# Bias of the depth-64 projections as a bf16 product on TensorE, in a graph kernel

### What is the reference?

```python
def _sage_conv(x, src, dst, Wl, Wr, b):
    agg = jax.ops.segment_sum(x[src], dst, num_segments=N)
    cnt = jax.ops.segment_sum(jnp.ones((src.shape[0],), x.dtype), dst, num_segments=N)
    mean = agg / jnp.maximum(cnt, 1.0)[:, None]
    return mean @ Wl.T + b + x @ Wr.T

h = jnp.maximum(_layernorm(x, axis=-1), 0.0)
# x = x + conv2(relu(conv1(h)))
x = x + _L0_gnn_ref(h, edge_index, L0_gnn_W1l, L0_gnn_W1r, L0_gnn_b1, L0_gnn_W2l, L0_gnn_W2r, L0_gnn_b2)
h = jnp.maximum(_layernorm(x, axis=-1), 0.0)
# per edge: relu([h[src], h[dst], edge_attr] @ W1 + b1) @ W2 + b2, then the mean over src
x = x + _L1_gnn_ref(h, edge_attr_64, src, dst, L1_gnn_W1, L1_gnn_b1, L1_gnn_W2, L1_gnn_b2)
```

### Which lines change?

`project` gets the bias. At the start of each depth-64 projection VectorE splits it into three bf16 rows (`make_bias`), and each product of a pair of windows is followed by a second matmul into the same PSUM columns: three rows of ones against the three bias rows (zeros for the first 64 columns of each window). ScalarE copies the kept half from PSUM to `own` (conv1_in and edge_in) in place of VectorE's addition. In conv2_in VectorE still adds the kept half to x, and GpSimd's addition over all of x is gone. VectorE's subtraction now signals ScalarE and TensorE by a semaphore of its own.

```diff
--- before.py
+++ after.py
@@ -470,7 +470,7 @@
             dve.tensor_scalar(k.shift_to[:], offset_i[:], k.part_no[:, 0:1], None, ALU.add)
 
 
-def project(nc, k, name, depth, weights, feed, relu, table, keep, steps=False, out=None, resident=False):
+def project(nc, k, name, depth, weights, feed, relu, table, keep, steps=False, out=None, resident=False, bias=None, own_part=None):
 
 
 
@@ -481,13 +481,16 @@
         turns, across = (GW // 2 + 1, P) if paired else (GW, depth)
         stage, h_t = pair(o.tmp, "stage", [P, 2 * turns if paired else GW, depth]), pair(o.tmp, "h_t", [across, turns, P])
         both_w, w_landed = (o.tmp("both_w", [P, 2, cols]), o.sem("w_landed")) if paired else (None, None)
+        if paired:
+            bias_left, bias_parts, bias_rows = o.tmp("bias_left", [PARTS, D]), o.tmp("bias_parts", [PARTS, PARTS, D], BF16), o.tmp("bias_rows", [PARTS, 2, 2, D], BF16)
+            bias_step, bias_made = o.sems("bias_step", "bias_made")
         split = resident or table is not None
         if not resident:
             rows = pair(o.tmp, "rows", [P, GW, PARTS, D], BF16) if split else pair(o.tmp, "rows", [P, GW, D])
         left = pair(o.tmp, "left", [P, GW, D]) if split else (None, None)
         turn_ps, rows_ps = pair(o.psum, "turn_ps", [P, turns if paired else GW + 1, P]), pair(o.psum, "rows_ps", [P, GW + 1, P])
         staged, turned, h_t_ready, product, kept = o.sems("staged", "turned", "h_t_ready", "product", "kept")
-        first_ready, second_ready, rows_ready = o.sems("first_ready", "second_ready", "rows_ready") if split else (None, None, None)
+        first_ready, left_made, second_ready, rows_ready = o.sems("first_ready", "left_made", "second_ready", "rows_ready") if split else (None, None, None, None)
         step = o.sem("step") if steps else None
         stored = pair(o.sem, "stored") if table is not None or not resident else None
         if resident:
@@ -531,18 +534,38 @@
                     return
 
                 dve.wait_ge(first_ready, g + 1)
-                dve.tensor_tensor(left[h][:], rows_ps[h][:, 0:GW, 0:D], rows_of(g, h)[:, :, 0, :], ALU.subtract)
-                keep(dve, rows_ps[h][:, 0:GW, D:cols], g, None, step).then_inc(kept, 1)
+                dve.tensor_tensor(left[h][:], rows_ps[h][:, 0:GW, 0:D], rows_of(g, h)[:, :, 0, :], ALU.subtract).then_inc(left_made, 1)
+                if own_part is None:
+                    keep(dve, rows_ps[h][:, 0:GW, D:cols], g, None, step).then_inc(kept, 1)
 
             def third_part(g, h, used, n):
                 dve.wait_ge(second_ready, g + 1)
                 dve.tensor_tensor(rows_of(g, h)[:, :, 2, :], left[h][:], rows_of(g, h)[:, :, 1, :], ALU.subtract).then_inc(rows_ready, 1)
+
+            def make_bias():
+
+                rest = bias[0:PARTS, :]
+                for i in range(PARTS):
+                    link(dve, dve.tensor_copy(bias_parts[:, i, :], rest), bias_step, 2 * i + 2)
+                    if i < PARTS - 1:
+                        link(dve, dve.tensor_tensor(bias_left[:], rest, bias_parts[:, i, :], ALU.subtract), bias_step, 2 * i + 3)
+                        rest = bias_left[:]
+                for i in range(PARTS):
+                    to = bias_rows[:, 0, 1, :]
+                    if i == 0:
+                        made = dve.tensor_scalar(to, bias_parts[:, i, :], k.ident[0:PARTS, i:i + 1], None, ALU.mult)
+                    else:
+                        made = dve.scalar_tensor_tensor(to, bias_parts[:, i, :], k.ident[0:PARTS, i:i + 1], to, ALU.mult, ALU.add)
+                    link(dve, made, bias_step, 2 * PARTS + 1 + i)
+                dve.tensor_copy(bias_rows[:, 1, 1, :], bias_rows[:, 0, 1, :]).then_inc(bias_made, 1)
 
             if paired:
                 dve.memset(both_w[0:D, 1, :], 0.0)
                 dve.memset(both_w[D:P, 0, :], 0.0)
                 for s in stage:
                     dve.memset(s[:, GW, :], 0.0)
+                link(dve, dve.memset(bias_rows[:], 0.0), bias_step, 1)
+                make_bias()
             if not split:
                 staggered(dve, (put, 0), (take, 2))
             else:
@@ -564,13 +587,16 @@
                 pe.wait_ge(h_t_ready, g + 1)
                 if n == 0 and paired:
                     pe.wait_ge(w_landed, 32 * len(weights))
+                    pe.wait_ge(bias_made, 1)
                 if n >= 2:
 
-                    pe.wait_ge(kept, g - 1)
+                    pe.wait_ge(kept if own_part is None else left_made, g - 1)
                 for i in range(turns):
                     if paired:
                         m = min(2, GW - 2 * i)
-                        mm = pe.matmul(rows_ps[h][:, 2 * i:2 * i + m, :], h_t[h][:, i, :], both_w[:, 0:m, :], start=True, stop=True)
+                        to = rows_ps[h][:, 2 * i:2 * i + m, :]
+                        pe.matmul(to, h_t[h][:, i, :], both_w[:, 0:m, :], start=True, stop=False)
+                        mm = pe.matmul(to, k.ones_b[0:PARTS, :], bias_rows[:, 0:m].rearrange("i m c d -> i m (c d)"), start=False, stop=True)
                     else:
                         mm = pe.matmul(rows_ps[h][:, i, 0:cols], h_t[h][:, i, :], weights[:], start=True, stop=True)
                 mm.then_inc(product, 1)
@@ -591,11 +617,15 @@
                 if n >= 2 and not resident:
 
                     act.wait_ge(stored[h], 16 * used)
-                act.copy(rows_of(g, h)[:, :, 0, :], rows_ps[h][:, 0:GW, 0:D]).then_inc(first_ready, 1)
+                last = act.copy(rows_of(g, h)[:, :, 0, :], rows_ps[h][:, 0:GW, 0:D])
+                if own_part is not None:
+
+                    last = act.copy(own_part[:, group(g), :], rows_ps[h][:, 0:GW, D:cols])
+                last.then_inc(first_ready, 1)
 
             def second_part(g, h, used, n):
 
-                act.wait_ge(kept, g + 1)
+                act.wait_ge(left_made, g + 1)
                 act.copy(rows_of(g, h)[:, :, 1, :], left[h][:]).then_inc(second_ready, 1)
 
             if not split:
@@ -977,8 +1007,6 @@
                 for h in range(2):
                     fetch(2 * i + h, h, MANY)
             fetch(NB - 1, (NB - 1) % 2, MANY)
-            if not sorting:
-                pool.tensor_tensor(k.x[:], k.x[:], wide(k.conv_b[1][:], 1, [P, WINDOWS, D]), ALU.add)
 
         @block.tensor
         def _(pe):
@@ -1799,11 +1827,6 @@
 
             return dve.scalar_tensor_tensor(stage[:], k.centred[:, group(g), :], 0.0, wide(k.rstd[:, group(g)], 2, shape), ALU.max, ALU.mult)
 
-        def keep_own(bias):
-            def keep(dve, part, g, rows, step):
-                return dve.tensor_tensor(k.own[:, group(g), :], part, wide(bias[:], 1, shape), ALU.add)
-            return keep
-
         def feed_mean(dve, stage, g, step):
 
             link(dve, dve.tensor_tensor(stage[:], acc[:, group(g), 0:D], wide(k.inv_count[:, group(g)], 2, shape), ALU.mult), step, g + 1)
@@ -1826,17 +1849,17 @@
             with nc.sbuf_tensor("centred", [P, WINDOWS, D], F32) as k.centred:
                 setup(nc, k, io)
 
-                project(nc, k, "conv1_in", D, [(slice(0, 2 * D), k.conv_w[0])], feed_norm, False, k.parts_table, keep_own(k.conv_b[0]), resident=True)
+                project(nc, k, "conv1_in", D, [(slice(0, 2 * D), k.conv_w[0])], feed_norm, False, k.parts_table, None, resident=True, bias=k.conv_b[0], own_part=k.own)
             conv(nc, k, "conv1", True)
             add_missed(nc, k, "missed1", io, k.parts_table, D1, False)
 
-            project(nc, k, "conv2_in", D, [(slice(0, 2 * D), k.conv_w[1])], feed_mean, True, k.parts_table, keep_x, steps=True, resident=True)
+            project(nc, k, "conv2_in", D, [(slice(0, 2 * D), k.conv_w[1])], feed_mean, True, k.parts_table, keep_x, steps=True, resident=True, bias=k.conv_b[1])
             conv(nc, k, "conv2", False)
             add_missed(nc, k, "missed2", io, k.parts_table, D, False)
             with nc.sbuf_tensor("centred2", [P, WINDOWS, D], F32) as k.centred:
                 second_norm(nc, k, acc)
                 k.own = acc[:].rearrange("p w d -> p (w d)")[:, 0:WINDOWS * D].rearrange("p (w d) -> p w d", d=D)
-                project(nc, k, "edge_in", D, [(slice((1 - i) * D, (2 - i) * D), io["L1_gnn_W1"][i * D:(i + 1) * D, :]) for i in range(2)], feed_norm, False, k.b_table, keep_own(k.edge_b1))
+                project(nc, k, "edge_in", D, [(slice((1 - i) * D, (2 - i) * D), io["L1_gnn_W1"][i * D:(i + 1) * D, :]) for i in range(2)], feed_norm, False, k.b_table, None, bias=k.edge_b1, own_part=k.own)
         sum_edges(nc, k, io["edge_attr_64"])
         add_missed(nc, k, "missed3", io, k.parts_table, D1, True)
```

### What did one profiled run look like?

The page is one execution under the profiler, slowest core; times in us unless marked ns, Lnnn a source line. Parts: engine busy times, 40 slices in busy tenths (PEclk is TensorE's granted clock), DMA queues, the critical chain, the costliest instruction groups (busy, mean ns, idle before and its releaser), DMA issues. The chain is left out here.

```text
span 4434.0 us, 173059 instructions
## 1 busy us (share of the span) xinstructions
PE 3736.1 (84%) x64703; PEld 3569.6 (81%) x64703; DVE 3795.7 (86%) x6757; ACT 1915.1 (43%) x4426; POOL 2992.5 (67%) x2761
## 2 busy tenths in 40 slices
PE   3799999999978999999477888888888878888866
PEld 3688888888868999999467878888878777888766
DVE  7799999999987888888848888888888888888887
ACT  3455555555545666666343332332333232333222
POOL 1677777777735666666437777777777777777760
PEclk9899999999999999999768999999999999999999
DMA  5233333333326554555145555555555555555542
GB/s 105 68 83 83 83 85 83 83 82 83 84 71 170 119 118 117 118 117 119 36 112 162 171 172 168 155 161 162 166 172 172 159 159 159 163 172 172 168 137 58
DMA packets 481195, 557.21 MB, mean 126 GB/s; under 512 B 180611, under 2 KB 437874, under 8 KB 480871
## 3 DMA queue, kind: packets, MB, share of 16 engines
q1 hardware_dynamic: 395782, 451.91, 36.3%
q0 software_dynamic: 84032, 103.47, 10.1%
q10 hardware_dynamic: 1266, 0.31, 0.0%
HBM read 478.48 MB, written 76.90 MB: 125 GB/s over the span
## 5 line engine op out<-in xcount | busy, mean ns | idle before, releaser
L1358 POOL DMA_INDIRECT sorted_edges<-edge_rows,edge_index x1566 | 1556.8, 994 | 564.5 <-issue 475.3
L969 POOL DMA_INDIRECT conv_got<-parts_table,conv_index x1060 | 1342.4, 1266 | 473.5 <-issue 235.9
L1081 ACT CAST conv_rows<-conv_rows_ps 128x384 bf16<-128x384 f32 x2226 | 1018.6, 458 | 685.9 <-PE conv_rows_ps L995 669.6
L995 PE MATMUL conv_rows_ps<-parts,conv_hot_t 128*128 128x192 bf16 x8268 | 1053.3, 247 | 81.7 <-DVE conv_hot_t L1147 81.7
L1012 PE MATMUL conv_sums<-conv_rows,conv_hot_d 128*128 128x193 bf16 (+1 forms) x8268 | 1056.0, 248 | 1.5 <-DMA conv_got<-parts_table,conv_index 1.5
L995 PEld LDWEIGHTS conv_rows_ps<-parts,conv_hot_t 128*128 128x128 bf16 x8268 | 697.9, 98 | 104.4 <-issue 53.8
L1419 PE MATMUL edge_sums<-edge_parts,edge_hot 128*128 128x64 bf16 (+1 forms) x15582 | 605.4, 201 | 205.9 <-DVE acc L1579 203.5
L1419 PEld LDWEIGHTS edge_sums<-edge_parts,edge_hot 128*128 128x128 bf16 x15582 | 565.6, 103 | 225.9 <-DVE acc L1579 170.1
L1012 PEld LDWEIGHTS conv_sums<-conv_rows,conv_hot_d 128*128 128x128 bf16 x8268 | 722.2, 98 | 3.0 <-DMA conv_got<-parts_table,conv_index 2.1
L1147 DVE TENSOR_SCALAR conv_hot_t<-conv_slot_row,node_of 128x768 bf16<-128x768 bf16 (+1 forms) x1484 | 553.0, 414 | 29.1 <-PE conv_rows_ps L995 25.0
L1387 PE MATMUL edge_rows_ps<-edge_attr_w,edge_attr_t 128*128 128x64 f32 x3132 | 427.1, 291 | 175.3 <-ACT edge_rows L1456 175.1
(11 more groups left out here) (189 smaller groups left out, 4379.1 us busy)
## 6 DMA issues: line engine op xcount, KB each, us to landing
edge_slot_row<-slot_rows SPq DMA_DIRECT2D x371, 224.0 KB
edge_edges<-sorted_edges SPq DMA_DIRECT2D x371, 224.0 KB
conv_slot_row<-slot_rows SPq DMA_DIRECT2D x424, 192.0 KB, 3.0
conv_slot_row<-slot_rows SPq DMA_DIRECT2D x318, 160.0 KB
edge_dst_row<-dst_rows SPq DMA_DIRECT2D x261, 192.0 KB
edge_attr<-in_edge_attr SPq DMA_DIRECT2D x260, 192.0 KB
sorted_edges<-edge_rows,edge_index POOLq DMA_INDIRECT x1566
conv_got<-parts_table,conv_index POOLq DMA_INDIRECT x1060
```

What stands on the lines that cost most here:

```text
L969: pool.indirect_dma_start(got[g][:, f, 0:PARTS * D], None, k.parts_table, bass.IndirectOffsetOnAxis(ap=index[h][:, g, at:at + 1], axis=0)) ...
L995: mm = pe.matmul(rows_ps[(bs * h + i) % banks][:, at:at + PARTS * D], hot_t[home[g]][:, v, u * P:(u + 1) * P], k.parts[:, 2 * (GU * g + u) ...
L1081: act.copy(rows[i % bufs][:, 0:n, 0:PARTS * D], rows_ps[(bs * h + i) % banks][:, 0:n * PARTS * D].rearrange("p (u d) -> p u d", u=n)).then ...
L1358: pool.indirect_dma_start(k.sorted, bass.IndirectOffsetOnAxis(ap=index[h][0:used, at:at + 1], axis=0), rows[j][0:used, t, :], None).then_i ...
```

### How fast was the old version?

| what | value |
|---|---|
| time, median of 3 (lowest to highest) | 4454.81 us (4432.99 to 4456.44) |
| profiled execution: time, span | 4435.72 us, 4434.0 us |
| busy share: PE, DVE, ACT, POOL | 84%, 86%, 43%, 67% |
| mean granted TensorE clock | 0.941 |
| GpSimd's addition to x (L981) | 1 instruction, 13.42 us, starts at 2142.7 us |
| VectorE's bf16 one-hot (L1147) | 1484 instructions, mean 414 ns |
| bias additions of VectorE (L1804), first to last start | conv1_in 76.7 to 110.1 us, edge_in 2224.5 to 2263.6 us, 14 each, median 614 and 615 ns |
| addition to x of VectorE (L1813), first to last start | conv2_in 1304.0 to 1340.6 us, 14, median 612 ns |

### Faster or slower?

The kernel now needs 1.2% more time.

| | median, us | lowest to highest, us |
|---|---|---|
| before | 4431.66 | 4427.38 to 4458.23 |
| with the change | 4494.72 | 4455.6 to 4541.75 |

The ratio is 1.0116, with a 95% interval of 1.0088 to 1.0144: slower by about 1.2%. This ratio is not the quotient of the two medians (1.0142), since it leaves out the executions more than 1.5% above the fastest of their kernel, four of the 16 with the change. The new kernel's times also spread over 86 us, against 31 us before. The forecast of 4442 us (4418 to 4454) missed, on the side it held least likely.

A forecast was written before the change was run, and what follows sets the result against it. It took VectorE, stalled during GpSimd's addition to x, to bound the second conv's end, and VectorE to be busiest in the loops. Terms -13.5 + 7 - 3 gave about -10 us: 4442 us predicted, range 4418 to 4454.

The forecast's parts named there:

- The starting point: Whole kernel: three times before spread over 23 us; 4444 us if the new median falls alike, 4424 at the low end.
- GpSimd's addition to all of x holds VectorE up for 13.5 us: End of second conv: VectorE's one-hot pair, 14.38 us beside GpSimd's addition, takes about 0.8 without it; 13.5 us back.
- The making of the bias rows costs 2.3 us ahead of each projection, 7 us in all: Ahead of each projection's first stage: memset and nine dependent VectorE operations, some 2.3 us, three times 7 us.
- The loops gain 3 us: Projection loops: TensorE becomes the bound near 2.5 us; conv1_in gains 1 us, conv2_in 1 to 2, edge_in about nothing.
- the sum: Whole kernel: -13.5 + 7 - 3, about -10 us, or 0.2%.
- The rival: TensorE in 42 groups: alternating fp32 and bf16 products cost 1 us more each, 40 us lost, 4485 us; slower: chance 0.05.
- ScalarE takes over one of VectorE's operations: Projection loops, per group: VectorE loses one operation of 0.61 us, ScalarE gains about 0.5 us.

### Why was the prediction wrong?

The kernel became 1.2% slower (ratio 1.0116, 1.0088 to 1.0144; medians 4494.72 and 4431.66 us) because each bias product has 3 rows and stands between products of 128 rows: at every such step TensorE waits before the next weight load, four times in a group and in both directions (0.65 and 0.22 us at granted clock 0.50, 0.33 us at the full clock), and with these gaps its clock also stays at the lower level for most of two of the three depth-64 projections (0.50 for 41 us of conv2_in). With the same products spread over all 128 rows, 125 of them zeros, the kernel took 4425.65 us (ratio 0.9981, 0.9955 to 1.0007).

Step by step, where a group is seven windows of rows, 14 groups in each of the three projections:

- **The starting point.** The forecast of 4442 us counted from 4454.81 us, the median of three executions, took 10 us off and allowed for a median that falls a little lower. Over 16 executions the kernel before has 4431.66 us, 23 us less, so 4442 us stood above it from the start. The measured change is +63 us by the medians where -10 us was forecast.

- **GpSimd's addition to all of x holds VectorE up for 13.5 us.** Right. The second conv shrank from 823.8 to 810.1 us. With that addition alone left out of the kernel before, it took 809.8 us, the kernel 4417.94 us against 4431.22 us, and the longest one-hot instruction 0.64 us in place of 14.08. In the kernel before, VectorE's pair of one-hot instructions ended within 0.2 us of GpSimd's 13.42 us addition. That VectorE is locked out meanwhile is the author's reading: what held it up the traces do not name.

- **The making of the bias rows costs 2.3 us ahead of each projection, 7 us in all.** Right: from the start of the block to the first stage it took 2.92 us in conv1_in instead of 0.55, 2.4 us more, and the same in the other two.

- **The loops gain 3 us.** This step failed, and with it the sum. It put the four bias products at 0.4 to 0.6 us a group on top of about 2.1 us of TensorE, without a row for that price and with nothing for the step to an operand of 3 rows and back. For products over all 128 rows the price holds: a pair of windows then took 0.54 us, where the fp32 product alone took 0.42, so about 0.4 us a group. With 3 rows the pair took 0.84 us at the full clock and 1.47 us at the lower one. A group took 3.49 and 6.1 us, where it had taken 2.57 to 3.0 us and the forecast was 2.5. The three projections grew by 25.5, 33.3 and 29.6 us, 88.4 us in all. Even over 128 rows the hoped-for 3 us did not come: the projections grew by 7.7 us together, which is what the bias rows cost and no gain behind them.

- **What the 88.4 us are made of**, worked out from the profiled execution. The bias rows: 3 x 2.4 = 7 us. The stall at the full clock: 3.49 us a group less the 2.57, 2.82 and 3.01 us of before, over 14 groups each, 29 us. The lower clock: 20 groups at 6.1 in place of 3.49 us, 52 us, and about 5 us for three groups in which it rose. Together 93 us against 88.4 measured. So the clock took more than the stall itself. It could also be behind the spread of the times: with all 42 groups at the lower level the kernel would be 42 x 2.6 = 110 us longer than with none, and the measured times span 86 us, from 4455.6 to 4541.75. That is not shown, and edge_out alone can move a time by 26 us (36.8 us in one profiled execution, 62.8 in another); only one execution of this kernel was profiled.

- **The rival named the right place and the wrong cause.** It said that fp32 and bf16 products in alternation might cost 1 us more a group, 4485 us, a price for which it gave no row; slower by over 0.5% was given 5%. That 4485 us comes near the measured 4494.72 us is in part luck: it is 30 us above the 4454.81 us it was counted from, and the measured time is 63 us above the 4431.66 us of 16 executions. And with the bias product in fp32 as well, over the same 3 rows, the kernel took 4686.28 us, in its one run, with a 0.65 us wait in front of the weight loads of every full pair's products, whether of 3 rows or of 128; and with it in bf16 over 128 rows no wait was left around it at the full clock. So in these runs it is the number of rows: 3 against 128 rows stalled, 128 against 128 didn't. What makes TensorE wait at such a step is not shown.

- **ScalarE takes over one of VectorE's operations.** A small gain, which the bias products used up: without the bias products, but with all the rest of the change, the projections took 47.5, 51.5 and 59.3 us against 47.3, 50.2 and 58.6 before, and each of the former holds 2.4 us for the bias rows. So the loops were 5 us shorter in all: 2.2 us in conv1_in, 1.1 in conv2_in and 1.7 in edge_in, where 1, 1 to 2 and nothing were forecast with the bias products in place.

- **The clock was left out of the sum.** The lower level held for 41 us of conv2_in with the change (granted clock 0.50 from 1333 to 1374 us) although the profile counts PE as busy throughout; the waits for issue, 0.65 and 0.22 us, stand on the weight-load row. With all 3-row products of a group gathered at its head, so that the step comes once, the clock was at 1.00 from 1313 us on and the kernel took 4438.94 us (ratio 1.0023, 1.0 to 1.0046). So the repeated steps, not the 3 rows as such, held it down; how they do so is not shown. By the sum above the lower level took 52 and 5 us of the 4507.6 us span, 1.3%.

### What carries over to other kernels?

A small product among large ones was not priced by its columns here (a pair took 0.84 us with 3 rows and 0.54 us with 128, at the full clock and with the same columns): look at the rows of its operand, and where they differ much from its neighbours', give it the same rows (with zeros) or gather such products so that the step comes seldom. Read the weight-load row (PEld) with its "issue" waits, since PE itself read 100% busy through such stalls here (41.00 of 41 us). And a pass of GpSimd over a large tile can be worth removing where VectorE has work beside it, even if nobody waits for its result: here, beside bf16 one-hot instructions, it was worth 14.0 us of the second conv. Take the starting time from more than three executions where a kernel's times lie in two clusters.

### What did the runs show of the hardware?

The wait at a step from 128 to 3 rows was 0.65 us on the weight-load row at granted clock 0.50 and 0.33 us at the full clock, after an fp32 product of 256 columns. On the way back, at 0.50, it was 0.22 us after the bf16 product of 3 rows and 0.65 us after the fp32 one. After an fp32 product of 128 columns it was 0.22 to 0.23 us at 0.50. So the wait had no fixed price in these traces: it went with the length of the product ahead. That of 256 columns which starts at 1358.67 us lasts 1.22 us by the profile, to 1359.89, and the next load begins at 1359.82; over 128 rows, in the timeline above, the load of the bias product at 97.65 us stands beside the product of 97.43 to 98.03 us. Not every difference in rows stalled: edge_out in the kernel before alternates transposes of 128 rows with fp32 products of 65 rows. Its weight loads, from the timeline:

```profile
4404.28 1.64 PEld L575 LDWEIGHTS edge_out_rows_ps<-edge_out,edge_out_h_t 65*128 65x128 f32 x14
4406.08 0.74 PEld L560 LDWEIGHTS edge_out_turn_ps<-ident,edge_out_stage 128*65 128x65 f32 x7 [0.16 <-issue]
4406.79 1.64 PEld L575 LDWEIGHTS edge_out_rows_ps<-edge_out,edge_out_h_t 65*128 65x128 f32 x14
4408.35 0.74 PEld L560 LDWEIGHTS edge_out_turn_ps<-ident,edge_out_stage 128*65 128x65 f32 x7
```

No wait stands ahead of the 65-row products there, and 0.16 us in these lines, 0.20 us at most in all of edge_out, ahead of the transposes. For comparison, with the 3-row products gathered at the head of a group they waited 0.17 us behind transposes of 128x128, at the full clock. Numbers of rows between 3 and 65 were not tried.

The granted clock could not be relied on ahead of its first change in these traces. The window of conv1_in in the kernel with the change prints 1.00:

```profile
74.00:97.00 23.00, 23.00 (x60) 11.34 (x58) 5.69 (x10) 7.27 (x14) 0.00 (x0) 1.00 0.13 36
```

But its groups follow each other at 6.1 us there, the pace of 0.50 in conv2_in, and at 3.49 us later on. With the fp32 bias product over 3 rows, too, conv1_in prints 1.00 while a group takes 9.1 us, as it does at 0.51 in conv2_in.

The last projection, edge_out, is the same code in every version of the kernel. It took 36.8 us in the profiled execution of the kernel before, at granted clock 0.96, and 62.8 us in that of the change without its bias products, at 0.50:

```profile
4379.40:4442.20 62.80, 58.53 (x281) 58.34 (x280) 20.88 (x39) 11.87 (x13) 0.00 (x0) 0.50 0.21 51
```

One block and its clock can thus move the whole time by 26 us, about the distance between the two clusters into which 25 times of the kernel before fall (4427.52 to 4434.28 us and 4453.36 to 4457.84 us). So a difference of 10 us is read from the blocks and not from a single time.
